# An audio-feature tower on eight cores: each finished block of output rows leaves in one DMA of 125 rows in place of one of 112 and one of 13

## The chip, the cores and the metric

The kernel runs on all 8 cores of one Trainium2 chip. Each core works alone on its own 16 of the 128 sequences; nothing is exchanged between cores. The metric is the device time of the slowest core in microseconds. Before the change the median of three runs was 156.21 us (155.4, 156.21 and 156.77).

Each core has a matrix engine (PE, with its weight load PEld), a vector engine (DVE), a scalar engine (ACT), a GpSimd engine (POOL) and a sync engine (SP), which computes nothing: here it issues every DMA of the program. A DMA's data are moved by the core's 16 DMA engines.

## The reference, cut to what matters

The input is `x` of 128 sequences by 250 steps by 256 features; two steps are fused into one, so a sequence has 125 rows.

```python
h = tok(x)          # fuse pairs of steps by conv_w, layernorm, + mean of the pair, gelu, layernorm
h = h + attn(layernorm(h), qk, ov)      # causal attention, one head
h = h + ffn(layernorm(h), w_gate, w_up, w_down)   # silu(gate) * up, then down; ternary weights
return h            # (128, 125, 256) float32
```

In `ffn` both the input rows and the product `silu(gate) * up` are rounded to whole numbers row by row before they are multiplied by the ternary weights. The last operation on every row is the sum `h + ffn`, and its result has to be written to memory: 16 sequences x 125 rows x 256 float32 a core, 2.05 MB.

## The kernel before, in words

A core's 16 sequences are 8 pairs. A sequence's 125 rows lie on 125 of the 128 partitions, so the running result `rows` is a tile of 128 partitions x 16 sequences x 256 features, and a pair is 512 contiguous float32 (2,048 bytes) in each partition. The output in memory is `out_rows`, 125 x 16 x 256, in which a pair's part of one row is again 2,048 contiguous bytes.

The stages are small named steps: `conv`, `turn_x`, the layernorm steps, the attention steps `turn_h` to `make_pv`, and for the feed-forward part `make_gate`, `make_up`, `silu`, `times_up`, `u_max`, `u_round`, `u_int`, `down`, `ffn_scale` and `add_ffn`, each for one sequence. Five tables at the top of the program (`TENSOR_ORDER`, `VECTOR_ORDER`, `SCALAR_ORDER`, `GPSIMD_ORDER`, `SYNC_ORDER`) write out, for each engine, in which order it runs its steps. An engine runs its table strictly in order; a step waits for the semaphores of the steps that it needs.

The part around the change is the end of the program:

- `u_int` (ACT or DVE, line 648 or 1007) leaves the rounded product of sequence i in `u16` as 125 x 1024 bf16.
- `turn_u` (SP, line 350) is a DMA that transposes `u16` into `uT`, 128 x 8 x 128 bf16, so that PE can contract over it. `uT` has three buffers, so `turn_u:i` also waits for `down:i-3`.
- `down` (PE, line 1178) waits for the landing of `turn_u:i` and makes 8 matmuls.
- `ffn_scale` and `add_ffn` (ACT line 656 and POOL line 513, or DVE line 1013) add the product to `rows`.
- `store` (SP, lines 352 to 359) waits for the `add_ffn` of its sequences and writes them out. `store:0` to `store:6` take a pair each; the last pair is split, `store:7` and `store:8` take one sequence each.

SP runs these in the order of its table; from `turn_u:7` on it reads:

```python
turn_u:7 store:0 turn_u:8 turn_u:9 store:1 turn_u:10 store:2 turn_u:11 turn_u:12
turn_u:13 store:3 turn_u:14 turn_u:15 store:4 store:5 store:6 store:7 store:8
```

`ROWS` (line 167) is the list of row ranges that a store goes through. At the end SP waits until all stores have landed (line 366), and the program is over.

Of the kernel before, what the change touches and what calls it, by code (L numbers as in the profile page):

```python
# [156 lines left out]
def build_audio_tower(nc, x_turned, conv_w, bias, b1, lns, qk, ov, w_gate, w_up, w_down, out):  # L157
    PAIRS = x_turned.shape[0]
    T, NSEQ, C = out.shape
# [4 lines left out]
    FH = 512  # L164
    ATT_SCALE = float(C) ** -0.5
    assert T <= P and C == 2 * P and F == 2 * FH and PAIR * C == FH and NSEQ == PAIR * PAIRS
    ROWS = [(0, 112), (112, T)]

    with ExitStack() as ctx:
        def sb(name, shape, dt=F32):  # L170
# [83 lines left out]
        def done(stage, n):  # L254

            name = ENGINE_OF[stage, n]
            steps = ORDERS[name]
            return finished[stage, name], sum(s == stage for s, _ in steps[:steps.index((stage, n)) + 1])
# [44 lines left out]
        def _(sp):  # L303
# [48 lines left out]
            def store(k):  # L352
# [3 lines left out]
                for i in range(i0, i1):  # L356
                    sp.wait_ge(*done("add_ffn", i))
                for r0, r1 in ROWS:
                    sp.dma_start(out[r0:r1, i0:i1, :], rows[r0:r1, i0:i1, :]).then_inc(stored, 16)
# [4 lines left out]
            for stage, n in ORDERS["sync"]:  # L364
                steps[stage](n)
            sp.wait_ge(stored, 16 * len(ROWS) * (PAIRS - 1 + PAIR))

# [868 lines left out]
```

## Time and profile before

| | |
|---|---|
| time, median of three runs | 156.21 us |
| time of the profiled execution | 154.79 us |
| its span on the slowest core (cores 0 and 6) | 152.6 us |
| shortest span of a core (core 3) | 149.4 us |
| busy share PE, PEld, DVE, ACT, POOL | 88%, 69%, 83%, 74%, 74% |
| DMA queue of SP, share of 16 engines over the span | 42.0% |
| written to memory a core | 2.05 MB |

The span runs from the first to the last instruction of a core; 2.2 us of the profiled execution's time lie outside it. The page gives shares for the whole span, and no engine's share tells what the end of the program waits for; for that the views in order of time are read: the timeline of SP, where a row is a DMA issue (or several alike in a row) and its length is the time that SP needs to issue it, not the time that the data take; and the table of windows, where the DMA share is the mean busy share of the core's 16 DMA engines in that stretch and GB/s is what they moved. The profiled execution is the fastest of the four times seen.

### The profile page before, as it was taken

How to read it: one execution, taken by the hardware profiler on the slowest of the kernel's cores; microseconds unless marked ns; L12 is line 12 of the kernel's file. 1: busy time of each engine (PE TensorE's matmuls, PEld its weight loads, DVE VectorE, ACT ScalarE, POOL GpSimd, SP SyncE). 2: the span in 40 equal slices, each digit the busy share in tenths (PEclk: the TensorE clock that was granted, in tenths of full speed). 3: DMA queues.
4: the chain of work that ended last, by engine and by line, in shares of the span. 5: the costliest groups of instructions: out<-in, count | busy, mean ns of one | idle time of the engine just before them, and what ended most of it. 6: DMA issues, size and time to landing. Idle time of an engine off the chain costs nothing.

```text
span 152.6 us, 2936 instructions; the slowest of 8 cores (149.4 to 152.6 us)
## 1 busy us (share of the span) xinstructions
PE 133.8 (88%) x790; PEld 106.0 (69%) x790; DVE 127.0 (83%) x374; ACT 113.3 (74%) x208; POOL 113.0 (74%) x213
## 2 busy tenths in 40 slices
PE   7399999999997879999999998999999977996550
PEld 6267776787985766999787776897767635775430
DVE  6203799999999799999999999999999993999611
ACT  3000638689888797999999999999999993998200
POOL 6002551878789999999788997999999999497410
PEclk9999999999999999999999999999999999999995
DMA  3899999940000000000100110013344796588795
GB/s 87 230 196 374 341 331 283 307 152 0 0 0 9 0 2 0 0 0 4 34 0 13 28 34 0 2 37 70 81 93 103 103 109 156 145 222 197 181 151 176
DMA packets 25465, 16.22 MB, mean 106 GB/s; under 512 B 21957, under 2 KB 22655, under 8 KB 25066
## 3 DMA queue, kind: packets, MB, share of 16 engines
q1 hardware_dynamic: 25450, 16.05, 42.0%
q8 instruction: 6, 0.10, 0.3%
q14 instruction: 9, 0.07, 0.2%
HBM read 8.75 MB, written 2.05 MB: 71 GB/s over the span
## 4 chain that ended last, share of the span: by engine, by line
PE 42%; POOL 19%; issue 15%; DMA 7%; DVE 7%; ACT 5%; SPq 1%; POOLq 0%; ACTq 0%; DVEq 0%
PE ring L1065 17%; PE ring L1178 7%; PE gate_ps L1157 5%; PE up_ps L1157 4%; PE ring L1096 4%; POOL hT_lo L452 4%; POOL rstd L418 3%; DMA xT<-in_x_turned 3%; PE ring L1068 3%; POOL rows L438 2%; POOL n L477 2%; DVE stats L751 2%; POOL rstda L418 2%; DMA qT<-q 2%; DMA uT<-u 2%
## 5 line engine op out<-in xcount | busy, mean ns | idle before, releaser
L1065 PE MATMUL ring<-conv_sb,xT 128*125 128x256 f32 x128 | 34.1, 413 | 2.4 <-DMA xT<-in_x_turned 2.4
L1065 PEld LDWEIGHTS ring<-conv_sb,xT 128*125 128x125 f32 x128 | 24.3, 201 | 7.6 <-DMA xT<-in_x_turned 2.7
L418 POOL TENSOR_TENSOR rstd<-var_eps,neg_half 125x2 f32<-125x2 f32 x24 | 19.0, 794 | 9.6 <-DVE var_eps L777 6.7
L1178 PE MATMUL ring<-w_tern,uT 128*125 128x256 bf16 x128 | 16.7, 274 | 7.1 <-issue 5.2
L970 DVE TENSOR_TENSOR u<-u,up_ps 125x1024 f32<-125x1024 f32 x16 | 19.4, 1211 | 2.6 <-PE up_ps L1157 2.5
L1178 PEld LDWEIGHTS ring<-w_tern,uT 128*125 128x125 bf16 x128 | 14.4, 137 | 10.2 <-issue 8.6
L642 ACT ACTIVATE u<-gate_ps,step_gate 125x1024 f32<-125x1024 f32 x16 | 17.7, 1108 | 2.6 <-PE gate_ps L1157 2.6
L975 DVE TENSOR_REDUCE u_max<-u 125x1 f32<-125x1024 f32 x16 | 19.2, 1203 | 0.0
L502 POOL TENSOR_SCALAR u<-u,u_scale 125x1024 f32<-125x1024 f32 x15 | 16.9, 1128 | 0.2
L1157 PE MATMUL gate_ps<-w_tern,qT 128*125 128x512 bf16 x64 | 16.5, 380 | 0.6 <-issue 0.4
L1157 PE MATMUL up_ps<-w_tern,qT 128*125 128x512 bf16 x64 | 16.5, 380 | 0.2 <-issue 0.2
L648 ACT ACTIVATE u<-u 125x1024 bf16<-125x1024 f32 x15 | 15.7, 1054 | 0.4 <-POOL u L502 0.3
L751 DVE BATCH_NORM_STATS2 stats<-ring 125x6 f32<-125x256 f32 x16 | 6.2, 419 | 8.0 <-PE ring L1068 8.0
L1157 PEld LDWEIGHTS gate_ps<-w_tern,qT 128*125 128x125 bf16 x64 | 8.2, 136 | 5.2 <-issue 2.0
L1157 PEld LDWEIGHTS up_ps<-w_tern,qT 128*125 128x125 bf16 x64 | 8.2, 136 | 4.2 <-issue 1.0
L559 ACT ACTIVATE rows<-rows,shift,rstd 125x256 f32<-125x256 f32 x14 | 7.8, 595 | 4.3 <-POOL shift L430 2.2
L452 POOL TENSOR_TENSOR hT_lo<-hT,hT_hi 128x500 fp32r<-128x500 f32 x8 | 10.3, 1292 | 0.6 <-ACT hT_hi L589 0.6
L533 ACT CAST attn_hi<-qk_sb 128x512 fp32r<-128x512 f32 x1 | 0.6, 620 | 13.2 <-DMA qk_sb<-in_qk 13.2
L751 DVE BATCH_NORM_STATS2 stats<-rows 125x6 f32<-125x256 f32 x24 | 9.6, 415 | 0.0
L438 POOL TENSOR_TENSOR rows<-rows,vec 125x512 f32<-125x512 f32 x7 | 9.0, 1291 | 0.7 <-ACT rows L559 0.7
L443 POOL TENSOR_TENSOR rows<-rows,vec 125x512 f32<-125x512 f32 x6 | 8.8, 1466 | 0.3
L418 POOL TENSOR_TENSOR rstda<-var_epsa,neg_half 125x2 f32<-125x2 f32 x8 | 8.5, 1060 | 0.4 <-DVE var_epsa L777 0.2
(133 smaller groups left out, 365.6 us busy)
## 6 DMA issues: line engine op xcount, KB each, us to landing
xT<-in_x_turned SPq DMA_DIRECT2D x7, 500.0 KB, 10.5
out_rows<-rows SPq DMA_DIRECT2D x7, 224.0 KB
w_raw<-in_w_gate SPq DMA_DIRECT2D x1, 1024.0 KB, 12.9
w_raw<-in_w_up SPq DMA_DIRECT2D x1, 1024.0 KB, 16.2
w_raw<-in_w_down SPq DMA_DIRECT2D x1, 1024.0 KB, 18.7
conv_sb<-in_conv_w SPq DMA_DIRECT2D x2, 256.0 KB, 4.4
xT<-in_x_turned SPq DMA_DIRECT2D x2, 250.0 KB, 5.0
vec<-in_lns SPq DMA_DIRECT2D x1, 256.0 KB, 8.9
```

Of the source, the lines that this page charges most:

```text
L418: pool.tensor_tensor(rstd[k][0:T, pair(p)], var_eps[k][0:T, pair(p)], neg_half[0:T, :], ALU.pow).then_inc(signal(f"rstd_{k}", p), 1)
L438: pool.tensor_tensor(rows[0:T, pair(p), :], rows[0:T, pair(p), :], both(g2), ALU.mult).then_inc(signal("h_scale", p), 1)
L452: pool.tensor_tensor(hT_lo[:, s, :, :], hT[:, s, :, :], hT_hi[:, s, :, :].bitcast(F32), ALU.subtract).then_inc(signal("hT_lo", p), 1)
L502: pool.tensor_scalar(values, values, u_scale[0:T, i:i + 1], ROUNDER, ALU.mult, ALU.add).then_inc(signal("u_round", i), 1)
L642: act.activation(u[0:T, i % U_BUFS, :], gate_ps[0:T, :], ACT.Silu, scale=step_gate[0:T, i:i + 1]).then_inc(signal("silu", i), 1)
L648: act.activation(u16[0:T, i % U16_BUFS, :], u[0:T, i % U_BUFS, :], ACT.Copy, bias=-ROUNDER).then_inc(signal("u_int", i), 1)
L751: dve.bn_stats(stats[k][0:T, i, :], src).then_inc(signal(f"stats_{k}", i), 1)
L970: dve.tensor_tensor(u[0:T, i % U_BUFS, :], u[0:T, i % U_BUFS, :], up_ps[0:T, :], ALU.mult).then_inc(signal("times_up", i), 1)
L975: dve.tensor_reduce(u_max[0:T, i:i + 1], u[0:T, i % U_BUFS, :], AX_X, ALU.max, apply_absolute_value=True).then_inc(signal("u_max", i), 1)
L1065: pe.matmul(dst, xT[:, PAIR * p + n, j, :], conv_sb[:, j, :], start=(j == 0), stop=False)
L1157: last = pe.matmul(dst[0:T, hh * FH:(hh + 1) * FH], qT[:, p % Q_BUFS, (i % PAIR) * CC + c, 0:T], wT[:, c, hh * FH:(hh + 1) * FH], start=(c ...
L1178: last = pe.matmul(dst[0:T, 0:C], uT[:, i % UT_BUFS, j, 0:T], wdT[:, j, :], start=(j == 0), stop=(j == FC - 1))
```

## The change

`ROWS` becomes a single range of all 125 rows (`T` is 125). Every store so issues one DMA in place of two, and the count that SP waits for at the end, `16 * len(ROWS) * 9`, falls by half with it. Which bytes are written, the order of the steps, the waits and the other four engines' instructions stay as they are.

```diff
--- before.py
+++ after.py
@@ -164,7 +164,7 @@
     FH = 512
     ATT_SCALE = float(C) ** -0.5
     assert T <= P and C == 2 * P and F == 2 * FH and PAIR * C == FH and NSEQ == PAIR * PAIRS
-    ROWS = [(0, 112), (112, T)]
+    ROWS = [(0, T)]
 
     with ExitStack() as ctx:
         def sb(name, shape, dt=F32):
```

On SP, in the stretch of the feed-forward part where stores alternate with the transposes `turn_u` (here from `turn_u:7` to the transpose before `store:3`; `x2` stands for two alike in a row), the difference is:

```order
 L350 DMA_TRANSPOSE uT<-u 128x8x128
-L359 DMA out_rows<-rows 112x512
-L359 DMA out_rows<-rows 13x512
+L359 DMA out_rows<-rows 125x512
 L350 DMA_TRANSPOSE uT<-u 128x8x128 x2
-L359 DMA out_rows<-rows 112x512
-L359 DMA out_rows<-rows 13x512
+L359 DMA out_rows<-rows 125x512
 L350 DMA_TRANSPOSE uT<-u 128x8x128
```

Between two transposes there is now one DMA where two stood; the same holds for `store:2` and `store:3`. At the very end of SP's program, after `turn_u:15`, the five stores `store:4` to `store:8` stand in a row, before as ten DMAs and now as:

```order
35 L350 DMA_TRANSPOSE uT<-u 128x8x128 x2
36 L359 DMA out_rows<-rows 125x512 x3
37 L359 DMA out_rows<-rows 125x256 x2
38 L169 UNCONDITIONAL_BRANCH
```

Three DMAs of a pair and two of a single sequence are left, and nothing follows them but the wait for their landing. On SP 18 store DMAs become 9; on PE, DVE, ACT and POOL no row differs.

## Rows read from the trace of the kernel before

**Rows 1.** The page: span, DMA share (tenths) and GB/s in 40 slices.

```profile
span 152.6 us, 2936 instructions; the slowest of 8 cores (149.4 to 152.6 us)
...
DMA  3899999940000000000100110013344796588795
GB/s 87 230 196 374 341 331 283 307 152 0 0 0 9 0 2 0 0 0 4 34 0 13 28 34 0 2 37 70 81 93 103 103 109 156 145 222 197 181 151 176
```

**Rows 2.** Timeline of SP's issues, core 6: start, length, line, operation, count.

```profile
127.08 1.26 SPq L350 DMA_TRANSPOSE uT<-u  x1
128.43 1.01 SPq L359 DMA_DIRECT2D out_rows<-rows  x2
129.54 4.46 SPq L350 DMA_TRANSPOSE uT<-u  x2
134.09 0.97 SPq L359 DMA_DIRECT2D out_rows<-rows  x2
135.16 1.23 SPq L350 DMA_TRANSPOSE uT<-u  x1
136.48 0.97 SPq L359 DMA_DIRECT2D out_rows<-rows  x2
137.54 3.94 SPq L350 DMA_TRANSPOSE uT<-u  x3
141.58 0.97 SPq L359 DMA_DIRECT2D out_rows<-rows  x2
142.66 3.42 SPq L350 DMA_TRANSPOSE uT<-u  x2
146.18 4.39 SPq L359 DMA_DIRECT2D out_rows<-rows  x10
```

**Rows 3.** Chain of waits, core 0: start, length, what.

```profile
135.62 0.54 SPq L359
136.16 0.05 issue
136.21 0.39 SPq L359
...
136.69 2.97 DMA uT<-u
139.66 0.09 issue
139.75 1.06 PE ring L1178 x8
```

**Rows 4.** Timelines of PE and DVE, core 6, the last rows of each.

```profile
145.55 1.06 PE L1178 MATMUL ring<-w_tern,uT 128*125 128x256 bf16 x8 [0.98 <-issue]
147.52 1.06 PE L1178 MATMUL ring<-w_tern,uT 128*125 128x256 bf16 x8 [0.91 <-issue]
...
148.62 0.48 DVE L1013 SCALAR_TENSOR_TENSOR rows<-ring,step_down,rows 125x256 f32<-125x256 f32 x1 [1.49 <-PE ring L1178]
```

**Rows 5.** Windows, core 6, the end: last two columns are DMA share and GB/s.

```profile
146.20:146.90 0.70, 0.41 (x4) 0.17 (x2) 0.25 (x1) 0.00 (x0) 0.05 (x1) 1.00 0.89 187
146.90:147.20 0.30, 0.00 (x0) 0.00 (x0) 0.23 (x1) 0.00 (x0) 0.00 (x0) 1.00 0.00 0
147.40:148.00 0.60, 0.48 (x5) 0.51 (x6) 0.00 (x0) 0.00 (x0) 0.00 (x0) 1.00 1.00 297
147.40:150.60 3.20, 1.06 (x8) 0.85 (x8) 0.48 (x1) 0.00 (x0) 0.00 (x0) 0.87 0.84 257
150.60:151.70 1.10, 0.00 (x0) 0.00 (x0) 0.00 (x0) 0.00 (x0) 0.00 (x0) 0.50 0.49 146
151.70:152.60 0.90, 0.00 (x0) 0.00 (x0) 0.00 (x0) 0.00 (x0) 0.00 (x0) 0.50 0.00 0
```

**Rows 6.** Windows, core 6: loads alone, then transposes alone.

```profile
15.00:16.00 1.00, 1.00 (x5) 0.87 (x6) 1.00 (x6) 0.62 (x1) 0.74 (x1) 1.00 1.01 373
126.00:127.00 1.00, 0.53 (x3) 0.56 (x4) 0.00 (x0) 0.21 (x1) 1.00 (x3) 0.50 0.93 210
```

## The prediction

> **What bounds the kernel now.** I began with the page's strip of 40 slices [rows 1]. It shows two stretches in which DMA works: the loads at the start (374 GB/s at the most) and the last third, which climbs to over 200 GB/s. The stores lie in the second, so only that stretch can change. Next, SP's timeline there [rows 2]: SP is nearly always issuing. Two issues of one store take about 0.97 us, and the ten issues of the last five stores 4.39 us, from 146.18 to 150.57, back to back. Then who waits for SP's DMAs: in the chain of core 0 [rows 3] the two issues of `store:2` (0.54 and 0.39 us) stand directly ahead of a transpose of 2.97 us, and PE starts `down` only when that has landed. The last `down` and the last sum are `down:15`, which starts on core 6 at 147.52 after 0.91 us of idle PE, and `add_ffn:15`, 148.62 to 149.10 [rows 4]. From there to the end of the span at 152.6 nothing computes. Last, the windows [rows 5] say what these 3.5 us are: at 146.9 the data of `turn_u:15` are through (share 0.00 until 147.2), at 147.2 the data of the last stores begin, 1.0 us after their first issue, and they end at 151.7; 0.9 us later the span ends. So the end is set by the chain transposes, `down`, sum, stores, and its last 4.5 us by how fast SP issues and 16 DMA engines write.
>
> **Removed: nine issues.** The second issue of `store:2` costs 0.39 us and 0.05 us to the next [rows 3]; 0.44 us is also what one of the ten takes (4.39 / 10, [rows 2]). At the end five issues take 2.2 us and are no longer what is late: `store:8` waits for the sum that ends at 149.10 and would be issued by about 149.5 in place of 150.57. That is 1.07 us, if the data kept pace. Ahead of the transposes four second issues go; on the chain of core 0 one of them lies, so 0.4 us, up to 0.9 us where the one after `store:3` counts too.
>
> **Moved: which DMA engines carry the data.** All 112-row parts are 16 x 7 rows, and in the stretch in which only stores move the 16 engines are all busy (share 1.00, 297 GB/s; 0.84 and 257 over the whole of it, [rows 5]). No row shows how a DMA of 125 rows is dealt out, so I bound it. At best it uses 16 engines too. At worst it uses one. What a row shows is dealing in equal numbers of whole rows, and 125 has no divisor from 6 to 16, so dealing of that kind leaves five engines with 25 rows each. I take five, the value nearest to the 112-row stores' even use of the engines, and assume that it is always the same five. The Trainium skill, page "DMA: Bandwidth & Descriptors", section "Why a DMA increments its semaphore by 16 and not by 1", says that the engines used are the largest number up to 16 that divides both sides' slowest dimension, on the sync queue the lowest-numbered ones. By that rule it is these five, and the sum stays as it is; no run here shows which engines they are.
>
> The pace of one engine: loads at share 1.01 move 373 GB/s [rows 6], 23.1 GB/s for each of 16; the stores at share 0.84 and 257 GB/s give 19.1 [rows 5]. I take 23.1, since five engines get less in each other's way, and keep 19.1 for the range. A pair is 125 x 2,048 = 256,000 bytes. On 16 engines it takes 0.69 us, on five 2.22 us, on one 11.1 us; a single sequence half of that.
>
> **The sum, on core 6.**
> - The transposes queue behind the stores on the five engines. One moves 128 x 1024 x 2 = 262,144 bytes; alone they run at 210 GB/s and share 0.93 [rows 6], 14.1 GB/s an engine, so 1.16 us each. The data of `store:2` start 1.0 us after its issue at 136.48 [rows 2], at 137.5. Behind them on the same five engines: 2.22, three transposes 3.48, `store:3` 2.22, two transposes 2.32, together 10.2 us, so `turn_u:15` is through at 147.7 and not at 146.9. That is 0.8 us late. It would be 1.8 us with the backlog of `store:1` (134.09 + 1.0 + 2.22 + 1.16 = 138.5, 1.0 us after 137.5), and 0.9 us early if nothing queued and two second issues were saved. I take 0.8. Its cover is gone here: PE has 0.91 us of idle time before `down:15` because it waits for that landing.
> - The last stores are 3 pairs and 2 single sequences: 3 x 2.22 + 2 x 1.11 = 8.9 us on the five engines (10.7 us at 19.1 GB/s) in place of 4.5. They begin 0.8 us after 147.2, at 148.0, and end at 156.9. The sum that ends at 149.1, or 0.8 us later, is long done by the time that `store:8` has its turn, so the 1.07 us of saved issues count for nothing.
> - The last 0.9 us stay. The span becomes 157.8 us, 5.2 more than 152.6.
>
> The profiled execution took 154.79 us, so the sum gives 160.0; the median of the runs is 156.21, 1.42 above it, and on that it gives 161.4. I forecast **161.0 us**, nearer to the median. PE, DVE, ACT and POOL have no row changed and cost nothing; their work up to `add_ffn:15` ends inside the stores' backlog.
>
> The case's own range: at the fast end 0.9 us early, 8.9 us and 0.9 us (147.2 - 0.9 + 8.9 + 0.9 = 156.1, +3.5, so 158.3 on the profiled execution); at the slow end 1.8 late and 10.7 us (160.6, +8.0, so 164.2 on the median).
>
> **Rivals.**
> - *All 16 engines carry a 125-row DMA, 7 or 8 rows each: faster.* One mechanism, SP's issue queue: the last issue ends at 149.5 in place of 150.57 (1.07 us), and 0.4 us goes ahead of the transposes. That gives 154.7 on the median, 1.0% less. For it: at the end SP issues ten in a row without a pause. Against: it needs uneven shares, of which no row tells. It decides from the point where the last stores are through as early as now: 1,024,000 bytes from 148.0 to 151.7 at 23.1 GB/s are 12 engines. The Trainium skill, same page, section "Rules for kernel authors", advises one transfer in place of two on disjoint partitions, because both would use all 16 engines. By that rule this rival holds; the 16 busy engines of [rows 5] bear it out for 112 rows alone. Chance 0.06.
> - *Five engines, but others each time: the same time.* Then no engine collects a backlog: a store lasts 2.22 us, the next goes elsewhere. `store:8`, issued by 149.5, would have its data from 150.5 to 151.6, against 151.7 now; transposes wait for their slowest engine, up to 0.8 us. So 156.1 to 156.9. Nothing in the rows speaks for or against it. Chance 0.06.
> - *An engine moves faster when its neighbours rest.* To break even five would need 1,024,000 / 5 / 3.7 us = 55 GB/s each. Against: in the stretch with share 0.49 an engine's busy time still gives 146 / (16 x 0.49) = 18.6 GB/s [rows 5]. Time about 156. Chance 0.02.
> - *One engine carries all:* 44 us for the last stores, 190 us and more. Chance 0.02.
>
> **The numbers.** The forecast has 0.84: equal dealing fits every stretch of the rows in which stores or loads run alone, and from six engines down to one no other number divides 125 but five and one. The range is 156.8 to 164.2: upward to the slow bound, downward past the case's own 158.3 to the upper edge of the second rival. About 1% is what a measurement of this kernel can tell from no change, 154.6 to 157.8. Slower by more: 0.84 and 0.02 less 0.01 for the forecast's lowest end, 0.85. Faster by more: half of the first rival, 0.03, and 0.01 for the third. Within: the rest, 0.11.
>
> **What would show it.** Right: in the last windows a DMA share of about 0.31 (5 of 16) at 100 to 120 GB/s for 7 us or more after `add_ffn:15`; SP's row of the last five issues about 2.2 us long but for a wait for the sum; a tail from the last sum to the span's end of some 8 us in place of 3.5; transposes behind a store that land about 3.5 us or more after issue where PE then waits. Wrong: a share near 0.8 in the tail and a span below 152 (first rival), or a share of 0.3 to 0.6 that ends near 151.7 (second). What would make only the size wrong is the pace of an engine in the tail, or a transpose's delay that PE's later steps pass on.

## The result and the profile after

The change is slower: 163.65 us (162.63 to 163.96, four runs) against 156.35 us for the kernel before in the same comparison. The ratio is 1.0449 with a 95% interval of 1.0371 to 1.0528, so 7.0 us more, between 5.8 and 8.3. The ratio leaves out executions in a slower state that any kernel on all eight cores falls into at times, two of these four, so it is not the quotient of the two medians. The profiled execution took 162.63 us with a span of 160.3 us on core 3; the mean span of the eight cores rose from 151.3 to 157.7 us.

The page of the changed kernel, the lines that answer to [rows 1]:

```profile
span 160.3 us, 2927 instructions; the slowest of 8 cores (155.8 to 160.3 us)
...
DMA  3999999500000000001010100224549558798732
GB/s 84 293 264 363 330 331 335 190 0 0 0 0 8 2 0 0 0 4 33 0 32 7 33 2 0 37 65 100 129 100 71 130 117 149 135 175 163 156 117 90
```

Nine instructions are gone, as many as store DMAs were saved. The strip falls off at the end: the last slices move 156, 117 and 90 GB/s, where before they moved 181, 151 and 176.

The timeline of SP on core 3 (start, length, line, operation, count) answers to [rows 2]:

```profile
127.79 1.23 SPq L350 DMA_TRANSPOSE uT<-u  x1
129.11 0.53 SPq L359 DMA_DIRECT2D out_rows<-rows  x1
129.75 5.26 SPq L350 DMA_TRANSPOSE uT<-u  x2
135.10 0.48 SPq L359 DMA_DIRECT2D out_rows<-rows  x1
135.67 2.49 SPq L350 DMA_TRANSPOSE uT<-u  x1
138.25 0.49 SPq L359 DMA_DIRECT2D out_rows<-rows  x1
138.83 5.44 SPq L350 DMA_TRANSPOSE uT<-u  x3
144.37 0.48 SPq L359 DMA_DIRECT2D out_rows<-rows  x1
145.38 3.37 SPq L350 DMA_TRANSPOSE uT<-u  x2
148.85 5.01 SPq L359 DMA_DIRECT2D out_rows<-rows  x5
```

A store now takes SP 0.5 us in place of 1.0. But the three transposes `turn_u:11` to `turn_u:13` take 5.44 us where they took 3.94 (the middle one alone 2.77), and from `turn_u:7` to the first of the last stores it is 21.06 us, not 19.10. The last five issues are not back to back any more; the last two, by the views of single issues at 152.47 and 153.54, begin as the sums below end.

The windows of core 3 (last two columns: DMA share, GB/s; the column before them is PE's granted clock) answer to [rows 5]:

```profile
148.80:149.60 0.80, 0.68 (x4) 0.27 (x2) 0.00 (x0) 0.09 (x1) 0.23 (x2) 0.50 1.28 286
149.60:150.40 0.80, 0.42 (x2) 0.45 (x3) 0.00 (x0) 0.39 (x1) 0.34 (x1) 0.50 1.13 212
150.40:159.60 9.20, 2.59 (x16) 2.34 (x14) 0.97 (x2) 0.00 (x0) 0.39 (x1) 0.69 0.32 110
153.00:159.00 6.00, 0.00 (x0) 0.00 (x0) 0.48 (x1) 0.00 (x0) 0.00 (x0) 0.72 0.32 118
159.60:160.40 0.80, 0.00 (x0) 0.00 (x0) 0.00 (x0) 0.00 (x0) 0.00 (x0) 0.50 0.00 0
```

This is the reading that decides. (The share adds up the times of all packets that start in the window, so it can exceed 1.) For 9.2 us the DMA share stands at 0.32, and 5 of 16 is 0.31. By 153.86 all five stores are issued, the data run on to 159.6, and still only five engines' worth of time is busy. 118 GB/s over five is 23.6 GB/s for one engine. Before, this stretch had shares of 0.84 to 1.00, and 0.49 in its last 1.1 us.

That each new store lands on the engines that the last one uses follows only if DMAs on different engines can run side by side. The windows around `store:0` and the transpose behind it, `turn_u:8`, show that they can:

```profile
130.00:132.00 2.00, 2.00 (x8) 1.21 (x7) 1.93 (x4) 0.30 (x1) 0.00 (x0) 0.57 0.31 73
132.00:132.40 0.40, 0.40 (x6) 0.40 (x5) 0.40 (x1) 0.40 (x1) 0.00 (x0) 1.00 0.88 243
```

In the first 2.0 us 73 GB/s moved 146 KB, so the 256 KB of `store:0` are not through at 132.0; yet in the next 0.4 us the share is 0.88, 14 engines' worth, because the transpose has begun on others. The trace's packets say the same: of those that start between 132.0 and 132.8, 46 have 2,048 bytes, as the store's rows do, and some 370 have the 256 of a transpose's. Stores on changing engines would show such shares in the tail. Which five engines carry the stores no run shows.

The landing of the transposes, from the views of line 350 for those that were issued or in issue after 127 us (before on core 6, then after on core 3; shortest, median and longest time from issue to landing):

```profile
DMA to landing us min/median/max: 2.7/2.8/3.0
...
DMA to landing us min/median/max: 2.8/4.5/5.3
```

PE and DVE of core 3, the rows that answer to [rows 4]:

```profile
144.24 2.64 PE L1178 MATMUL ring<-w_tern,uT 128*125 128x256 bf16 x16 [2.57 <-issue]
147.54 1.94 PE L1178 MATMUL ring<-w_tern,uT 128*125 128x256 bf16 x8 [0.65 <-ACT ffn L656]
149.98 3.01 PE L1178 MATMUL ring<-w_tern,uT 128*125 128x256 bf16 x16 [0.50 <-issue]
...
151.96 0.48 DVE L1013 SCALAR_TENSOR_TENSOR rows<-ring,step_down,rows 125x256 f32<-125x256 f32 x1 [5.74 <-PE ring L1178]
153.03 0.48 DVE L1013 SCALAR_TENSOR_TENSOR rows<-ring,step_down,rows 125x256 f32<-125x256 f32 x1 [0.58 <-PE ring L1178]
```

PE stands idle for 2.57 us. The row names no releaser, but `turn_u:11`, issued at 138.83, landed 5.3 us later, at 144.13, just ahead of the matmuls at 144.24; before, the longest idle time of PE in this part was 1.03 us. Eight matmuls of `down` take 1.94 us at the end where they took 1.06; the granted clock in that stretch is 0.50, the lower of its two levels, after these waits. The last sum ends at 153.51 and not at 149.10.

### The profile page after: what moved, and what is told of

The parts are those of the page before. It is cut to its first block, busy times and chain, and to the rows that moved or that the text cites. A ratio compares the mean times of both kernels' runs of the same rounds, so it can differ in the third digit from the quotient of the medians.

```text
span 160.3 us, 2927 instructions; the slowest of 8 cores (155.8 to 160.3 us)
## 1 busy us (share of the span) xinstructions
PE 137.5 (86%) x790; PEld 109.1 (68%) x790; DVE 127.2 (79%) x374; ACT 113.1 (71%) x208; POOL 112.8 (70%) x213
## 4 chain that ended last, share of the span: by engine, by line
PE 66%; issue 11%; POOL 9%; DVE 5%; DMA 3%; ACT 1%; SPq 1%; DVEq 0%; POOLq 0%; ACTq 0%
PE ring L1065 16%; PE ring L1178 11%; PE gate_ps L1157 9%; PE up_ps L1157 9%; PE ring L1096 9%; DMA xT<-in_x_turned 3%; PE ring L1148 3%; PE ring L1068 2%; PE ring L1130 2%; POOL rstd L418 2%; DVE stats L751 2%; POOL hT_lo L452 2%; POOL rows L438 2%; POOL rstda L418 1%; PE ring L1088 1%
## 5 line engine op out<-in xcount | busy, mean ns | idle before, releaser
L1178 PE MATMUL ring<-w_tern,uT 128*125 128x256 bf16 x128 | 19.2, 303 | 7.6 <-issue 6.9
L1178 PEld LDWEIGHTS ring<-w_tern,uT 128*125 128x125 bf16 x128 | 16.8, 155 | 11.1 <-issue 9.8
L642 ACT ACTIVATE u<-gate_ps,step_gate 125x1024 f32<-125x1024 f32 x16 | 17.7, 1109 | 4.6 <-PE gate_ps L1157 4.6
L1157 PE MATMUL gate_ps<-w_tern,qT 128*125 128x512 bf16 x64 | 17.4, 396 | 0.4 <-issue 0.4
L1157 PE MATMUL up_ps<-w_tern,qT 128*125 128x512 bf16 x64 | 17.3, 394 | 0.2 <-issue 0.2
L1157 PEld LDWEIGHTS gate_ps<-w_tern,qT 128*125 128x125 bf16 x64 | 8.7, 142 | 5.3 <-issue 2.3
L513 POOL TENSOR_TENSOR rows<-ffn,rows 125x256 f32<-125x256 f32 x9 | 6.5, 726 | 6.5 <-ACT ffn L656 6.5
L533 ACT CAST attn_hi<-qk_sb 128x512 fp32r<-128x512 f32 x1 | 0.6, 618 | 11.6 <-DMA qk_sb<-in_qk 11.6
```

The costliest lines, as they stand in the source:

```text
L642: act.activation(u[0:T, i % U_BUFS, :], gate_ps[0:T, :], ACT.Silu, scale=step_gate[0:T, i:i + 1]).then_inc(signal("silu", i), 1)
L1157: last = pe.matmul(dst[0:T, hh * FH:(hh + 1) * FH], qT[:, p % Q_BUFS, (i % PAIR) * CC + c, 0:T], wT[:, c, hh * FH:(hh + 1) * FH], start=(c ...
L1178: last = pe.matmul(dst[0:T, 0:C], uT[:, i % UT_BUFS, j, 0:T], wdT[:, j, :], start=(j == 0), stop=(j == FC - 1))
```

## The experiments

The theory: a DMA of 125 rows runs on the same five engines each time, 25 rows on each, and whatever SP issues after it queues behind it there. The rivals were five engines that change from store to store, a cost that lies in one place only (tail or early stores), and a cost of having one DMA in place of two.

**Tail alone.** Only `store:4` to `store:8` are whole.

```diff
-                for r0, r1 in ROWS:
+                for r0, r1 in (ROWS if k < 4 else [(0, T)]):
```

> Only the last five stores are whole DMAs of 125 rows; the four stores between the transposes stay split in 112 and 13. Theory (a 125-row DMA runs on the same five engines, 25 rows each, and the transposes and stores queue behind one another there): the last stores' data take 1,024,000 / 5 bytes at 23 to 24 GB/s, 8.5 to 8.9 us from about 147.2, end near 156 and the span near 156.8, so +4.2 us, 160.5. The transposes land as in the kernel before. Rival 1 (five engines, but others each time): 156 to 157. Rival 2 (the cost lies in the transposes that queue behind the early stores): within 1 us of before.

Measured: 1.0311 of the kernel before (1.0204 to 1.0418), 4.9 us. SP's timeline and the windows of its slowest core, core 7, span 159.0 us:

```profile
128.43 1.23 SPq L350 DMA_TRANSPOSE uT<-u  x1
...
139.36 3.87 SPq L350 DMA_TRANSPOSE uT<-u  x3
...
147.50 4.78 SPq L359 DMA_DIRECT2D out_rows<-rows  x5
```

```profile
152.00:154.00 2.00, 0.00 (x0) 0.00 (x0) 0.00 (x0) 0.00 (x0) 0.00 (x0) 0.67 0.31 121
154.00:156.00 2.00, 0.00 (x0) 0.00 (x0) 0.00 (x0) 0.00 (x0) 0.00 (x0) 0.50 0.33 121
156.00:158.00 2.00, 0.00 (x0) 0.00 (x0) 0.00 (x0) 0.00 (x0) 0.00 (x0) 0.50 0.32 112
158.00:159.00 1.00, 0.00 (x0) 0.00 (x0) 0.00 (x0) 0.00 (x0) 0.00 (x0) 0.50 0.01 5
```

The three transposes take 3.87 us, as before the change, and the tail has the share of 0.31 to 0.33. The transposes of this core land as before, with a median of 2.9 us:

```profile
DMA to landing us min/median/max: 2.8/2.9/4.5
```

Both rivals fall: neither do the engines change, nor is the cost all in the early stores. The tail costs somewhat more than the 4.2 us expected.

**Early stores alone.** Only `store:0` to `store:3` are whole.

```diff
-                for r0, r1 in ROWS:
+                for r0, r1 in ([(0, T)] if k < 4 else ROWS):
```

> Only the four stores between the transposes are whole DMAs of 125 rows; the last five stay split in 112 and 13. Theory (same five engines, queues behind one another): the transposes behind a whole store land up to 2 us later, the first of the last stores is issued 1 to 2 us later, and the last stores then take their 5.6 us as before: +1.8 us, 158.1. Rival 1 (others each time): within 0.8 us of before. Rival 2 (the whole cost comes from here): 162 to 164.

Measured: 1.0105 (1.0002 to 1.0208), 1.65 us. Core 0, span 157.4 us, the same rows of SP:

```profile
128.54 1.26 SPq L350 DMA_TRANSPOSE uT<-u  x1
...
139.70 5.70 SPq L350 DMA_TRANSPOSE uT<-u  x3
...
150.36 5.24 SPq L359 DMA_DIRECT2D out_rows<-rows  x10
```

Now the three transposes take 5.70 us, their median time to landing is 4.2 us, and the tail is that of 16 engines again (share 0.71):

```profile
DMA to landing us min/median/max: 2.8/4.2/5.5
```

```profile
153.00:155.00 2.00, 0.04 (x1) 0.00 (x0) 0.48 (x1) 0.00 (x0) 0.00 (x0) 1.00 0.71 218
```

The size fits the theory, but the interval reaches down to nearly nothing, so the time does not refute the first rival here. Nor do the landings: a transpose that needs all 16 engines would wait behind a store on any five. What refutes that rival is the tail. The two parts together give 4.2% of the 4.5% that the change costs, well within the intervals.

**All 128 partitions in one DMA.** The output gets 128 rows, of which the last three are zeros and are dropped; GpSimd sets partitions 96 to 127 to zero at the start, where it is idle, and DVE waits for that before its step `scale_1`.

```diff
-    ROWS = [(0, 112), (112, T)]
+    ROWS = [(0, P)]
...
+            pool.memset(rows[96:P, :, :], 0.0).then_inc(rows_padded, 1)
...
-    out = nc.dram_tensor("out_rows", (t, own, c), F32, kind="ExternalOutput").ap()
+    out = nc.dram_tensor("out_rows", (P, own, c), F32, kind="ExternalOutput").ap()
```

> Every store is one DMA, but of all 128 partitions, into an output of 128 rows of which the last three are zeros and are cut off. Half the issues as in the change, 8 rows for each of 16 engines. Theory: the last issue ends 1.07 us earlier and up to 0.4 us is saved ahead of the transposes: 154.9 to 155.3, 0.7 to 1.0% less than before; the share of the DMA engines in the tail stays near 0.8. Rival (one DMA in place of two costs by itself, whatever the row count): 160 or more.

Measured: 0.9875 (0.9783 to 0.9968). It was run again with more runs:

> The stores of all 128 partitions in one DMA again, with more runs: 0.7 to 1.3% below the kernel before. If half the issues save nothing: no difference.

Measured: 0.9820 (0.9769 to 0.9871), 2.8 us faster than the kernel before. So the single DMA is not the cost; the same nine issues fewer are a gain as soon as the row count lets 16 engines share. The gain, 2.0 to 3.6 us by the interval, is more than the 1.5 us that the first rival of the prediction gave it, and more than expected. Core 6 of the second profile, span 152.9 us, SP and then windows:

```profile
128.94 1.26 SPq L352 DMA_TRANSPOSE uT<-u  x1
...
146.79 3.71 SPq L361 DMA_DIRECT2D out_rows<-rows  x5
```

```profile
148.00:149.00 1.00, 0.66 (x6) 0.69 (x7) 0.20 (x1) 0.00 (x0) 0.32 (x1) 1.00 0.92 332
149.00:150.00 1.00, 0.40 (x4) 0.16 (x2) 0.48 (x1) 0.00 (x0) 0.00 (x0) 1.00 0.94 365
```

332 and 365 GB/s at shares of 0.92 and 0.94: the same bytes and three rows more, on nearly all engines.

**112 rows and no more.**

```diff
-    ROWS = [(0, 112), (112, T)]
+    ROWS = [(0, 112)]
```

> The 13-row DMAs are left out, so rows 112 to 124 of each sequence are not written; the issues are as few as in the change, the 112-row DMAs are those of before. Theory: as with 128 rows, 154.8 to 155.3. If the issues saved at the end count for nothing, 156.3. Rival (one DMA in place of two costs by itself): 160 or more.

Rows 112 to 124 are left out, so the output is incomplete and a tenth fewer bytes are written.

Measured: 0.9863 (0.9777 to 0.9948), 2.2 us less than before. It agrees with the padded store: 16 engines and nine issues fewer are worth about that, although here the missing bytes may have a part in it. The expectation was somewhat low (1.0 to 1.5 us).

**Other row counts, two DMAs as before.**

```diff
-    ROWS = [(0, 112), (112, T)]
+    ROWS = [(0, 119), (119, T)]
```

> Two DMAs a store as before, but of 119 and 6 rows: the number of issues is that of the kernel before, only the dealing changes. Theory (equal numbers of whole rows, so 119 = 7 x 17 goes over seven engines): 17 + 1 rows on an engine, 1.5 us a pair in place of 2.2 for the whole one; the last stores take about 6.1 us in place of 4.5 and the transposes come about 1 us later: +2 to +3 us on the kernel before. Rival 1 (119 rows go over 16 engines, 7 or 8 each, and the cost of the change came from having one DMA): within 0.5 us. Rival 2 (any count that is no multiple of 16 goes over five engines): as much as the change, +7.

Measured: 1.0261 (1.0186 to 1.0336), 4.1 us, more than expected. Windows of core 7, span 159.7 us, over the data of the last stores, and its last issues:

```profile
155.00:156.00 1.00, 0.00 (x0) 0.00 (x0) 0.48 (x1) 0.00 (x0) 0.00 (x0) 0.50 0.41 100
...
157.00:158.00 1.00, 0.00 (x0) 0.00 (x0) 0.00 (x0) 0.00 (x0) 0.00 (x0) 0.50 0.47 165
...
151.60:158.80 7.20, 3.38 (x16) 2.98 (x14) 0.96 (x2) 0.00 (x0) 0.00 (x0) 0.50 0.42 140
```

```profile
149.62 6.89 SPq L359 DMA_DIRECT2D out_rows<-rows  x10
```

Seven of 16 engines are a share of 0.44; over the whole of the data it is 0.42, in the fullest windows of 1 us 0.47, where in the one shown 165 GB/s over seven is 23.6 GB/s for one. So the dealing is as the theory says, and both rivals fall. The size missed: the data of the last stores begin about 2.0 us after their first issue, not 1.0, and take 7.2 us, not 6.1, because over the whole an engine moved only 20 GB/s (140 over seven). The last sum also came late, at 155.50, and the last issue ended at 156.51, but the engines never ran dry (the lowest share of a window of 1 us is 0.41), so it is not shown that this cost anything.

```diff
-    ROWS = [(0, 112), (112, T)]
+    ROWS = [(0, 113), (113, T)]
```

> Two DMAs a store of 113 and 12 rows: one row more in the first than in the kernel before. Theory (equal numbers of whole rows; 113 is a prime number): one engine carries all 113 rows of a store, 231,424 bytes at 24 GB/s, 9.6 us a pair; on that engine eight pairs and the transposes between them add up to 86 us from the first store at about 129.5 on, so a span near 216 us and a time near 220. Rival (uneven dealing over 16 or over some fixed number of engines): 156 to 164.

Measured in one run: 220.93 us, where about 220 was expected. Core 5, span 218.5 us:

```profile
178.16 34.56 SPq L359 DMA_DIRECT2D out_rows<-rows  x10
```

```profile
180.00:214.00 34.00, 3.50 (x16) 3.09 (x16) 0.97 (x2) 0.00 (x0) 0.00 (x0) 0.50 0.08 28
```

One row more in the first DMA costs about 63 us against the 157.7 us of the kernel before in this comparison: 28 GB/s at a share of 0.08, a little over one engine of 16 (0.06), with the 12-row DMAs beside it. The Trainium skill, page "DMA: Bandwidth & Descriptors", section "Why a DMA increments its semaphore by 16 and not by 1", gives the number of engines as the largest up to 16 that divides the slowest dimension of both sides, here the row count. The traces agree for three counts: 125 at a share of 0.32 (five), 119 at 0.47 (seven), 113 at 0.08 (one).

## Why the prediction was right, and where its sizes were off

The sign, the five engines and the range held; the size was short, 161.0 against 163.65, and 5.2 against 7.0 us. A table of five slowest cores, and of the mean of all eight cores, puts the difference in its place (issue times from the rows shown and the same rows of the other cores; the end is the span):

| kernel | `turn_u:7` to first of the last stores | from there to the end | the same two, mean of eight cores |
|---|---|---|---|
| before, core 6 | 19.10 | 6.4 | 18.5 and 6.5 |
| the change, core 3 | 21.06 | 11.5 | 20.3 and 11.6 |
| tail alone whole, core 7 | 19.07 | 11.5 | 18.7 and 11.4 |
| early stores alone whole, core 0 | 21.82 | 7.0 | 20.5 and 7.5 |
| padded to 128, core 6 | 17.85 | 6.1 | 17.7 and 6.2 |

From `turn_u:7` on the slowest core takes 7.0 us more: 2.0 up to the first of the last stores, 0.5 until their data begin, 4.7 for the data, and 0.2 less behind them. The sum had 0.8, nothing, 4.4 and nothing.

- **What bounds the kernel.** Held: the stretch from the first store on carries all of the difference, in two parts that can be switched on by themselves.
- **Five engines, always the same.** Held (0.32; 0.31 to 0.33 with the tail alone). The prediction assumed the second half; the tail shows it, since DMAs on other engines do run side by side.
- **The pace of an engine, 23.1 GB/s.** Held at the end of the tail (23.6), missed for the early stores. There the windows in which one runs without the transpose behind it have five engines' share and far fewer bytes (`store:0` to `store:3` of core 3):

```profile
130.20:131.80 1.60, 1.60 (x6) 1.00 (x5) 1.60 (x4) 0.10 (x1) 0.00 (x0) 0.53 0.32 71
136.20:137.60 1.40, 1.40 (x11) 1.15 (x10) 1.40 (x4) 1.40 (x3) 1.30 (x3) 1.00 0.33 72
140.00:141.20 1.20, 0.59 (x6) 0.62 (x7) 1.17 (x2) 1.01 (x3) 1.20 (x3) 1.00 0.33 100
145.60:147.00 1.40, 1.29 (x7) 0.88 (x5) 0.62 (x2) 0.08 (x1) 0.00 (x0) 0.50 0.31 72
```

71 or 72 GB/s over five is 14 GB/s for one engine, below even the 19.1 kept for the range; `store:2` has 20. A row of the kernel before came nearer: over `store:2` on core 6 a share of 0.77 moved 215 GB/s, 17.5 GB/s an engine (the row below). Why an engine is slower there the runs don't show.

```profile
137.50:138.70 1.20, 1.20 (x9) 0.88 (x8) 1.13 (x4) 1.05 (x2) 1.20 (x3) 1.00 0.77 215
```

- **The last stores, 8.9 us in place of 4.5.** Nearly: 9.2 us, from 150.4 to 159.6; the tail alone cost 4.9 us in time against the 4.4 of the sum. The last piece to the span's end was 0.7 us, not 0.9.
- **The transposes behind the early stores, 0.8 us late.** This term was mis-sized. The first of the last stores is issued 2.0 us later on the slowest core, 1.8 us in the mean of the cores, and 1.65 us is what the early stores cost by themselves in time. The pace above is one reason. Another is the backlog of `store:1`, which I had worked out (1.0 us more) and kept for the range: it is there in part. The rows place 0.8 of the 2.0 us between `store:1` and `store:2` and 1.0 between `store:2` and `store:3`, and there SP itself is held up: one transpose behind `store:1` takes 2.49 us to issue in place of 1.23, one behind `store:2` 2.77 in place of 1.26. The sum has no term for a longer issue.
- **The data of the last stores begin 1.0 us after their first issue.** Off by half a microsecond: 148.85 to 150.4, because until then the DMA engines are busy with `turn_u:15` (shares of 1.28 and 1.13), which landed 3.8 us after its issue at 146.98.
- **The sum that ends at 149.1, or 0.8 us later.** Missed: it ended at 153.51, through late transposes and `down` at the lower clock. It costs nothing here, as the engines are busy with the stores ahead of the last one until after 156. It does shorten the stretch from the last sum to the end, 6.8 us where the prediction named some 8.
- **The saved issues count for nothing.** Held for the change. Their worth, 1.47 us, was too low: 2.2 and 2.8 us where 16 engines carry the data. How that divides between the tail (0.3 us by the table) and the transposes (1.2 us), and what the rest of the time difference is, the runs don't settle.
- **The range.** That the time still lies in it has some luck: the transposes were later than the 1.8 us of its slow end, and the tail's 9.2 us made up for that, well below the 10.7 there.
- **The rivals.** 16 engines fall by the share of 0.32; changing engines by the same share with several stores queued, and by data that end at 159.6 and not near 151.7; faster engines by 23.6 GB/s, one engine by 118 GB/s. The Trainium skill, page "DMA: Bandwidth & Descriptors", section "Rules for kernel authors", advises one 128-partition transfer in place of two on disjoint halves of the partitions. The runs agree for 128 rows (0.9820); one transfer of 125 rows was slower than two (1.0449).

## What to carry to other kernels

Before two DMAs are merged, look at how many DMA engines the merged one can use: here 112 and 128 rows kept 16 engines busy, 125 rows five and 113 rows one. The sign of too few engines is a DMA share that stands at k/16, for k engines, while DMAs are waiting; the transposes issued behind such stores were late too. And take the pace of an engine from the stretch in which the DMA will run: the loads' 23.1 GB/s fitted the tail, and the early stores had 14 to 20. Where the output may be padded, one DMA of 128 rows gives both the even spread and the saved issue: here 0.9820 of the kernel before.

## What the runs showed of the hardware that was not expected

Stores on five engines delayed the landing of the transposes from 2.8 to 4.5 us in the median, and behind `store:0` the other eleven engines did not work ahead: between 130.20 and 131.80 the share is 0.32. `turn_u:8` has its first data at about 132.0, 2.2 us after SP began to issue it at 129.75; for `turn_u:7`, with no store ahead of it, that was about 1.2 us. The issue itself took 2.43 us, not 1.23. So the delay reaches back to SP and lies not only in the queues of the five engines; what holds the issue up the runs don't show.

An engine moved 14 GB/s at the start of three of the four early stores, and 20 in the fourth, against 23.6 in the tail. And the step from 112 rows to 113, from 157.7 to 220.93 us, was forecast only with the theory in hand, then to within 1 us by the pace of a single engine.
